# Non-local attention and whitening: theta and phi from four passes a tile, with the sum of weight halves and rests moved to VectorE and operand copies moved to DMA

## What was changed

- The two blocks of stationary weights (halves, rests) become one block with the columns [theta hi, phi hi, theta lo, phi lo]. One pass over the rounded half of x gives both hi*hi (output rows 0 to 63) and lo*hi (rows 64 to 127). The pass over the rest of x uses the first 64 columns. A tile so takes four passes where it took six.
- ScalarE copies rows 64 to 127 out of the accumulator, and VectorE adds them to rows 0 to 63, into `tp_val`. What rounds, pools and subtracts afterwards reads `tp_val`, in SBUF, and not the accumulator.
- ScalarE writes the rounded halves of theta and phi once; the second copies in the stacks are made by two DMAs a tile, issued on SyncE.
- The item two places on waits for the sum and for the pooled g, and no longer for the rest of theta. The order on VectorE and ScalarE is changed with it.
- The factor sigma is folded into w_out once, and VectorE's scaling of the reciprocal for every tile is gone.

```diff
@@ -83,8 +83,7 @@
         w_t = sb("w_t", [P, CC, DA])
         w_p = sb("w_p", [P, CC, DA])
-        w_tp_hi = sb("w_tp_hi", [P, CC, P], F32R)
-        w_tp_lo = sb("w_tp_lo", [P, CC, P], F32R)
+        w_tp = sb("w_tp", [P, CC, P], F32R)
         w_gs = sb("w_gs", [P, CC, DG])
         w_g_hi = sb("w_g_hi", [P, CC, DG], F32R)
         w_g_lo = sb("w_g_lo", [P, CC, DG], F32R)
...
@@ -225,9 +225,10 @@
                     dve.tensor_copy(phi[SHIFT:SHIFT + 1, buf, :],
                                     ones[SHIFT:SHIFT + 1, 0:1].to_broadcast([1, M])).then_inc(s_const, 1)
                 dve.wait_ge(s_setup_dma, 16 * SETUP_LOADS)
-                tp = [(w_t[:, :, :], slice(k * DA, (k + 1) * DA)) for k in range(3)]
-                tp.append((w_p[:, :, :], slice(3 * DA, P)))
-                pairs = [(raw, w_tp_hi[:, :, cols], w_tp_lo[:, :, cols]) for raw, cols in tp]
+                dve.tensor_scalar(w_o[:, :], w_o[:, :], sig[:, 0:1], None, ALU.mult).then_inc(s_wscaled, 1)
+                dve.wait_ge(s_wscaled, 1)
+                pairs = [(raw[:, :, :], w_tp[:, :, k * DA:(k + 1) * DA], w_tp[:, :, (k + 2) * DA:(k + 3) * DA])
+                         for k, raw in enumerate((w_t, w_p))]
                 pairs += [(w_gs[:, :, :], w_g_hi[:, :, :], w_g_lo[:, :, :]), (w_o[:, :], w_o_hi[:, :], w_o_lo[:, :])]
                 for raw, hi, _lo in pairs:
                     dve.tensor_copy(hi, raw).then_inc(s_whi, 1)
...
@@ -355,11 +356,31 @@
                             sp.dma_start(theta[SHIFT:SHIFT + 1, u, cols].bitcast(F32),
                                          neg_max[:, t % TURNS, j:j + 1].bitcast(F32)).then_inc(s_row[t % 2], 16)
+                    def copy_theta(k):
+                        buf, place = which(k)
+                        cols = slice(place * NT, (place + 1) * NT)
+                        sp.wait_ge(s_th_hi, k + 1)
+                        sp.dma_start(theta[2 * DA:3 * DA, buf, cols].bitcast(F32),
+                                     theta[0:DA, buf, cols].bitcast(F32)).then_inc(s_copied[buf], 16)
+
+                    def copy_phi(k):
+                        buf, place = which(k)
+                        cols = slice(place * P, (place + 1) * P)
+                        sp.wait_ge(s_phihi, k + 1)
+                        sp.dma_start(phi[DA:2 * DA, buf, cols].bitcast(F32),
+                                     phi[0:DA, buf, cols].bitcast(F32)).then_inc(s_copied[buf], 16)
+
                     load_xt(2)
                     load_xt(3)
                     if opening:
-                        for k in range(4, TILES + 2):
-                            load_xt(k)
+                        for k in range(TILES):
+                            if k + 4 < TILES + 2:
+                                load_xt(k + 4)
+                            copy_theta(k)
+                            if k >= 1:
+                                copy_phi(k - 1)
+                        copy_phi(TILES - 1)
+                        sp.wait_ge(s_copied[0], 32 * TILES)
                         for t in range(2):
                             turn_max(t)
                         for t in range(2):
...
@@ -369,9 +390,14 @@
                         load_xn(t)
                     for q in range(last_q):
                         t, b = divmod(q, MB)
-                        _n, kind, k = at_step.get(q - 4, (None, None, None))
-                        if kind == "project" and k + 4 < loads:
-                            load_xt(k + 4)
+                        for before in (3, 4, 5):
+                            _n, kind, k = at_step.get(q - before, (None, None, None))
+                            if kind == "project" and before == 3:
+                                copy_theta(k)
+                            elif kind == "project" and before == 4 and k + 4 < loads:
+                                load_xt(k + 4)
+                            elif kind == "project" and before == 5:
+                                copy_phi(k)
                         if b == 5 and t >= 1:
                             store_y(t - 1)
                             if t + 2 < tiles:
...
@@ -399,7 +427,7 @@
                         if kind == "chunk":
                             pe.wait_ge(s_z, k + 1)
                         elif kind == "project":
-                            pe.wait_ge(s_th_lo, k + 1)
+                            pe.wait_ge(s_sum, k + 1)
                             pe.wait_ge(s_gpool, k + 1)
                         elif kind == "moments":
                             pe.wait_ge(s_momadd, k + 1)
...
@@ -412,14 +440,13 @@
                         acc = acc2[:, 0:NT]
                         if k >= 2:
                             pe.wait_ge(s_xhi, k - 1)
-                        for cc in range(CC):
-                            pe.matmul(acc, w_tp_hi[:, cc, :], x_hi[:, slot, cc, :], start=(cc == 0), stop=False)
-                            pe.matmul(acc, w_tp_lo[:, cc, :], x_hi[:, slot, cc, :], start=False, stop=False)
+                        pe.matmul(acc, w_tp[:, 0, :], x_hi[:, slot, 0, :], start=True, stop=False)
                         if k >= 2:
                             pe.wait_ge(s_xlo, k - 1)
                         for cc in range(CC):
-                            last = pe.matmul(acc, w_tp_hi[:, cc, :], x_lo[:, slot, cc, :],
-                                             start=False, stop=(cc == CC - 1))
+                            pe.matmul(acc[0:2 * DA, :], w_tp[:, cc, 0:2 * DA], x_lo[:, slot, cc, :],
+                                      start=False, stop=False)
+                        last = pe.matmul(acc, w_tp[:, 1, :], x_hi[:, slot, 1, :], start=False, stop=True)
                         last.then_inc(s_tp, 1)
                     def project_g(acc2, k):
...
@@ -444,7 +471,7 @@
                         image, c_in = divmod(c, CHUNKS)
                         if c_in == 0:
                             done = TILES * (1 if opening else image)
-                            pe.wait_ge(s_phi, 2 * done)
+                            pe.wait_ge(s_copied[image % 2], 32 * TILES * (1 if opening else (image + 1) // 2))
                             pe.wait_ge(s_philo, done)
                             pe.wait_ge(s_th_lo, done)
                         for h in range(2):
...
@@ -556,24 +583,24 @@
                         act.wait_ge(s_g, k - 1)
                         act.copy(x_hi[:, k % 2, :, :], x_raw[:, k % 2, :, :]).then_inc(s_xhi, 1)
+                    def rest_tp(k):
+                        act.wait_ge(s_tp, k + 1)
+                        if k >= 2:
+                            act.wait_ge(s_sum, k - 1)
+                        act.copy(tp_val[2 * DA:, k % 2, :], half_of("project", k)[2 * DA:, 0:NT]).then_inc(s_rest_tp, 1)
+
                     def theta_hi(k):
                         buf, place = which(k)
-                        act.wait_ge(s_tp, k + 1)
-                        act.copy(theta[0:SHIFT, buf, place * NT:(place + 1) * NT],
-                                 half_of("project", k)[0:SHIFT, 0:NT]).then_inc(s_th_hi, 1)
-
-                    def stack_phi(k):
+                        act.wait_ge(s_sum, k + 1)
+                        act.copy(theta[0:DA, buf, place * NT:(place + 1) * NT],
+                                 tp_val[0:DA, k % 2, :]).then_inc(s_th_hi, 1)
+
+                    def phi_hi(k):
                         buf, place = which(k)
                         cols = slice(place * P, (place + 1) * P)
                         act.wait_ge(s_phipool, k + 1)
-                        if k >= 2:
-                            act.wait_ge(s_philo, k - 1)
-                        act.copy(phi_hi[SHIFT:, k % 2, :], phi_pool[SHIFT:, k % 2, :]).then_inc(s_phihi, 1)
-                        act.wait_ge(s_phihi, k + 1)
-                        for m in range(2):
-                            act.copy(phi[m * DA:(m + 1) * DA, buf, cols],
-                                     phi_hi[SHIFT:, k % 2, :].bitcast(F32)).then_inc(s_phi, 1)
+                        act.copy(phi[0:DA, buf, cols], phi_pool[:, k % 2, :]).then_inc(s_phihi, 1)
                     def copy_g(k):
                         act.wait_ge(s_gT, k + 1)
...
@@ -604,11 +631,12 @@
                     if opening:
                         for k in range(TILES + 1):
                             if k >= 1:
+                                rest_tp(k - 1)
+                                split_x(k + 1)
                                 theta_hi(k - 1)
-                                split_x(k + 1)
                             if k >= 2:
-                                stack_phi(k - 2)
-                        stack_phi(TILES - 1)
+                                phi_hi(k - 2)
+                        phi_hi(TILES - 1)
                         copy_g(0)
                         for k in range(LEAD):
                             exp_sum(k)
...
@@ -629,11 +657,13 @@
                             elif kind == "turn_g" and before == 1:
```

(63 more changed lines are left out.)

## The program it belongs to

```python
theta = x @ w_theta                        # [B, 4096, 32]
phi = maxpool2x2(x @ w_phi)                # [B, 1024, 32]
attn = softmax(theta @ phi.T)              # [B, 4096, 1024]
g = maxpool2x2(x @ w_g)                    # [B, 1024, 128]
y = sigma * ((attn @ g) @ w_out) + x       # [B, 4096, 256]
...
f = y_flat - mean(y_flat)                  # 256 x 65536
ff = (1 - 1e-3) * f @ f.T / (n - 1) + 1e-3 * I
out = gamma * (inv(cholesky(ff)) @ f) + beta
```

## Where the time went without the edit

| | before |
|---|---|
| time, median of 3 runs | 2772.15 us (2772.04 to 2776.58) |
| profiled execution | 2765.86 us, span 2764.2 us |
| PE busy | 2571.0 us, 93% |
| PEld busy | 1843.2 us, 67% |
| DVE busy | 1926.6 us, 70% |
| ACT busy | 1747.4 us, 63% |
| POOL busy | 1472.7 us, 53% |
| mean granted TensorE clock | 0.979 of full speed |

### Its profile

One profiled execution on the slowest core, in us unless ns is written; L12 is line 12 of the kernel. 1 busy time (PEld: TensorE's weight loads), 2 busy tenths in 40 slices (PEclk: granted clock), 3 DMA queues, 4 the chain that ended last, 5 costly groups with the idle time before them and its releaser, 6 DMA issues. The chain is left out here.

```text
span 2764.2 us, 35439 instructions
## 1 busy us (share of the span) xinstructions
PE 2571.0 (93%) x10883; PEld 1843.2 (67%) x10883; DVE 1926.6 (70%) x2505; ACT 1747.4 (63%) x3091; POOL 1472.7 (53%) x1032
## 2 busy tenths in 40 slices
PE   5999999999999999999999999999999976898988
PEld 3666666666666666666666666666666645777777
DVE  7677777777777777777777777777776643555555
ACT  5667676767676767676767676766676711444444
POOL 3566666666666666666666666666666630111111
PEclk8999999999999999999999999999999986999999
DMA  2323232323232333322233223322222243888885
GB/s 81 107 84 99 84 100 85 99 87 97 88 96 90 94 92 92 93 91 94 90 96 89 94 92 95 90 94 91 93 84 70 77 159 104 301 313 301 307 293 205
DMA packets 167875, 338.18 MB, mean 122 GB/s; under 512 B 85280, under 2 KB 85664, under 8 KB 167712
## 3 DMA queue, kind: packets, MB, share of 16 engines
q1 hardware_dynamic: 149280, 269.09, 31.0%
q0 software_dynamic: 18432, 67.12, 6.2%
HBM read 201.66 MB, written 134.22 MB: 122 GB/s over the span
## 5 line engine op out<-in xcount | busy, mean ns | idle before, releaser
L588 ACT ACTIVATE dump<-ps_scores,neg_max 128x1024 bf16<-128x1024 f32 x512 | 570.8, 1115 | 402.9 <-DVE neg_max L689 400.1
L511 PE MATMUL ps_oy<-e_val,g_val 128*128 128x512 f32 x1536 | 786.2, 593 | 0.0
L596 ACT ACTIVATE e_val<-ps_st 128x512 f32<-128x512 f32 x1024 | 590.1, 598 | 261.1 <-PE ps_st L488 257.0
L689 DVE TENSOR_REDUCE neg_max<-ps_scores 128x1 fp32r<-128x1024 f32 x512 | 623.7, 1219 | 64.7 <-PE ps_scores L451 60.8
L451 PE MATMUL ps_scores<-phi,theta 96*128 96x512 f32 x1024 | 527.0, 596 | 7.3 <-ACT dump L588 6.5
L488 PE MATMUL ps_st<-theta,phi 97*128 97x512 f32 x1024 | 450.3, 440 | 53.0 <-ACT e_val L596 49.0
L796 POOL TENSOR_TENSOR x_lo<-x_raw,x_hi 128x1024 fp32r<-128x1024 f32 x126 | 300.4, 2384 | 317.8 <-ACT x_hi L557 317.8
L819 POOL TENSOR_TENSOR y_split<-y_val,y_split 128x1024 fp32r<-128x1024 f32 x127 | 304.5, 2397 | 224.7 <-DVE y_split L738 224.7
L451 PEld LDWEIGHTS ps_scores<-phi,theta 96*128 96x128 f32 x1024 | 195.9, 192 | 254.0 <-issue 235.4
L806 POOL TENSOR_TENSOR e_lo<-e_val,e_hi 128x512 fp32r<-128x512 f32 x256 | 341.9, 1336 | 20.5
L488 PEld LDWEIGHTS ps_st<-theta,phi 97*128 97x128 f32 x1024 | 192.5, 188 | 180.9 <-ACT e_val L596 117.0
(11 more groups left out here) (169 smaller groups left out, 4638.5 us busy)
## 6 DMA issues: line engine op xcount, KB each, us to landing
x_raw<-in_xT SPq DMA_DIRECT2D x128, 512.0 KB, 3.6
x_nat<-in_xN SPq DMA_DIRECT2D x128, 512.0 KB, 5.6
out<-y_val POOLq DMA_DIRECT2D x128, 512.0 KB, 4.7
y_spill<-y_val SPq DMA_DIRECT2D x127, 512.0 KB, 2.9
theta<-y_spill SPq DMA_DIRECT2D x64, 512.0 KB, 4.9
y_split<-y_spill SPq DMA_DIRECT2D x64, 512.0 KB, 5.0
theta<-neg_max SPq DMA_DIRECT2D x512, 0.5 KB, 3.2
y_spill<-y_val SPq DMA_DIRECT2D x2, 256.0 KB, 2.0
```

The lines of the kernel that those rows point to most:

```text
L511: pe.matmul(acc, g_val[:, u, b, :], e_val[:, q % RING, :], start=first, stop=last).then_inc(s_av, 1)
L588: act.activation(dump[:, k % 2, :], half_of("chunk", k), ACT.Exp, bias=neg_max[:, t % TURNS, j:j + 1].bitcast(F32), accum_out=total[:, t % ...
L596: act.activation(e_val[:, q % RING, :], ps_st[:, q % 2, :], ACT.Exp).then_inc(s_e, 1)
L689: dve.tensor_reduce(neg_max[:, t % TURNS, j:j + 1], half_of("chunk", k), AX.X, ALU.max, negate=True).then_inc(s_max, 1)
```

## On the chip

Run time went up by 6.5%.

| | after | before |
|---|---|---|
| time, median | 2954.43 us (2949.43 to 2959.49) | 2772.10 us (2767.01 to 2776.58) |
| ratio of the times | 1.0649, 95% interval 1.0616 to 1.0682 | |
| span of the profiled execution | 2957.8 us | 2764.2 us |
| mean granted TensorE clock | 0.954 | 0.979 |

What follows compares the result with a forecast made beforehand. TensorE was taken to set the pace in the attention stream, busy 482 of 500 us. 2772 - 55 (passes saved) + 14 (given back) = 2731 us, between 2706 and 2765, with a chance of 0.86 of being faster.

Steps and rivals of the forecast that it cites:

- the price of the passes: TensorE in the attention stream: two passes fewer on each of 120 tiles, 240 x 0.23 us, 55 us saved.
- VectorE's amount of work: VectorE: sum 0.68 us a tile against dropped scaling of 0.71; theta's subtraction from 0.68 to 1.1-1.5 us, 50 to 100 us more.
- what is given back, 0.12 us a tile: ScalarE's and VectorE's little slack ahead of step 37 of an image meets the shorter TensorE side: 14 us lost.
- The other side of the forecast: Loaded VectorE holds back maxima and residuals; TensorE waits 0.7 us more a tile, 84 us, giving 2801 us; chance of slower 0.09.

## Afterwards

### Why the prediction was wrong

**The measured cause.** The kernel became 182 us slower (2772.1 to 2954.4 us) because the change strung more handovers between VectorE and ScalarE into the loop that paces the projections. With all of its instructions kept and four of them moved (theta's subtraction one step later, the copy out of the accumulator ahead of the step's exponential, the pooling of phi behind the next maximum, the rounding of theta out of the step with the split of x), the kernel took 2785.8 us. Order alone was worth 161 to 169 of the 182 us (the first by the kernel before as measured beside that run, 2764.7 us). The sum, the copy out of the accumulator and the copies by DMA were all still there, so none of them costs that much by itself. Of the 11.9 us that an image became longer, 9.6 are TensorE's added idle time; up to 4.9 were lost at the lower of its two clocks, which did not occur in the stream before and holds for 9.8 us an image after; 3.7 were saved by the passes, and 1.1 is assigned to nothing.

**Right: the price of the passes.** The prediction took 0.23 us for each of 240 passes, 55 us. With two passes a tile put back into the changed kernel it took 3011.6 us, 57 us more. That the two numbers agree so well is in part luck: with the passes back TensorE also idled 1.0 us an image less and ran 3.1 us an image longer at the lower clock.

**Near: VectorE's amount of work.** The sum was priced at 0.68 us and took 0.683. Theta's subtraction was expected at 1.1 to 1.5 us instead of 0.68 and took 0.94, less than the range. The split of y, which the prediction left out, went from 0.78 to 1.16 us. In all VectorE was busy for 107.7 us an image against 102.9. Theta's subtraction is not what made the kernel slow: cut to 8 of 512 columns, in one run, it still took 2927 us, 27 less. The Trainium skill, "SBUF — State Buffer", section "Who interferes with whom", says that a VectorE instruction with two SBUF inputs contends with a GpSimd instruction that reads SBUF, and one with at most one such input, outside the two-port modes, does not. The trace agrees: the subtraction had one SBUF input before and took 0.68 us, has two after and took 0.94 and, shifted, 1.77 us; in the order with all four moves it took 1.40 us on 512 columns and still 0.92 us on 8, so most of its length there is not its own work.

**Wrong: what is given back, 0.12 us a tile.** This is the step that failed. It measured (11.9 + 3.7) / 8 = 1.95 us a tile, sixteen times as much. The prediction compared shares of busy time (482, 372 and 346 of 500 us) and concluded that VectorE and ScalarE have room. But each takes its list in order, and the question was what stands between the end of g's passes and the next exponential:

- The pooling of phi used to run during the passes of g, from the accumulator. Behind the change pooling of g, a wait for ScalarE's copy (0.78 us), the sum (0.68 us) and the pooling (0.67 us) all come after those passes and ahead of the maximum. The copy itself stood behind an exponential; with theta's subtraction already later, putting the copy first saved 46 us.
- The subtraction of theta stood in VectorE's list at a place where the rounded theta was not there yet, as ScalarE rounds it behind an exponential that waits for VectorE's own maximum. VectorE stood still for 107 us there (53 before the change), with residuals and the next maximum behind it. One step later the wait was gone and the kernel 52 us faster.
- The rounding of theta was seen to fall into the step that also splits x, but was priced as nearly nothing. With the first two moves made, TensorE's wait for the exponential behind that row of work is 2.98 us where it was 1.38 before the change. That wait came down only to 2.46 us when the rounding was moved, so most of what the move gave lies elsewhere. Moving the rounding one step on, with the pooling already later, took the time from 2866 to 2786 us, the largest of the single effects, each taken on top of the ones before.

**Missed: the clock.** The prediction took 0.23 us a pass throughout. Behind waits of 1.7 to 3 us the granted clock fell to 0.50 in places, and passes started 0.43 us apart for some microseconds. This made waits dearer than they look, and made the gain fragile: even with all four moves, and theta's subtraction cut to 8 columns on top, images at full clock took 134.8 to 135.5 us and the others 138.5 to 139.8, against 138.0 before the change. No run changed the clock alone, so its share of the 182 us is a bound from the trace (4.9 of 11.9 us an image) and not a measurement.

**The other side of the forecast.** The prediction's way to a slower kernel was that VectorE, loaded with the sum and a stretched subtraction, holds back maxima so that TensorE waits 0.7 us more a tile. The held-back maxima were what happened; the reason was order in the main and not load, and the size was nearly three times as large.

**Left open.** The kernel with all four moves takes 2786 us, 14 to 21 us more than the kernel before, and none of the 55 us of passes shows in it. Its two images at full clock took 138.1 and 138.2 us, no less than before; with theta's subtraction cut to 8 columns such images took 134.8 to 135.5 us, but the clock fell more often and the whole kernel gained nothing (2790 us). How much of this is VectorE's stretched work and how much the clock was not separated. Pooling later by itself, on top of the first two moves, brought nothing (2866 against 2856 us, intervals overlapping), while theta's subtraction doubled to 1.77 us beside GpSimd. Whether the pooling's place matters at all without that collision was not tried.

### What to carry to other kernels

An engine at 70% of the span is no proof of room: where engines take their lists in order and hand results back and forth, list what stands between the event that frees the work (here the end of g's passes) and the event that the pacing engine waits for, on every engine, before and after the change. An operation cut in two with the halves on two engines adds a handover each way; put the half that others wait for ahead of the long work of its step, and whatever nobody waits for (rests, second copies) a step or two later. And price a wait of TensorE at more than its length, if the trace shows that the clock falls behind such waits.

### What the runs showed of the hardware

- A wait of 2.38 us of TensorE was followed by some 6 us at a granted clock of 0.50, while the kernel before, with waits of at most 1.4 us in the stream, stayed at 1.00. Not every such wait did it: behind one of 2.13 us passes kept their 0.23 us. With all four moves made, the clock fell in the stream at seven waits of 1.7 us and at five of 2.46 us, and not at the others of these lengths, so the length of one wait does not settle it.
- In one execution the same instructions ran through an image in 134.8 to 135.5 us or in 138.5 to 139.8 us, and stretches with the granted clock at 1.00 were the short ones.
- A subtraction on VectorE with both inputs in SBUF took 0.92 us on average for 8 columns in one order of the work and 0.42 us in another, and for 512 columns 0.87 to 1.77 us: where it falls beside GpSimd's work counted more than its size.
